# Four attentions with 16-wide heads rewritten: key-major scores, packed heads, expert weights loaded later

### What does this kernel compute?

```python
def _L1_xattn_ref(query, key, value, Wq, bq, Wk, bk, Wv, bv, Wo, bo):
    Q = (query @ Wq + bq).reshape(B, Lq, NHEAD, D_K).transpose(0, 2, 1, 3)
    ...
    scores = jnp.einsum('bhqd,bhkd->bhqk', Q, K) * scale
    attn = jax.nn.softmax(scores, axis=-1)
    context = jnp.einsum('bhqk,bhkd->bhqd', attn, V)
    ...
    return context @ Wo + bo
```

### What does the change do?

The four attentions of 16-wide heads go to a new function, `heads_of_16`; the first attention stays. A head now has 32 rows: its 16 dimensions twice, so that one product of the split keys' high part with [high queries; low queries] and one of the low part take the place of three; self is split in this way too. Scores by query serve the maxima alone. Then the negative maxima are transposed into two spare rows of the queries, and PE makes the scores again with keys as the output's partitions, already shifted by the maximum, four heads in four banks; ACT makes exponentials of four heads at a time, straight into the layout of the output product. The values have a column of ones, which gives the sums. In linear and rope (and raw) all other pieces go through one bank, and the program is unrolled over the sequences. The expert weights are loaded when the sorted experts begin.

```diff
-def mask_row(nc, core, tag, allow8, hidden, one_row, sb):
...
+def heads_of_16(nc, core, tag, kind, A, x, gate, xn, xnT, before, out=None):
...
+    self_, linear, raw, rope = [kind == k for k in ("self", "linear", "raw", "rope")]
+    CH, W, hd, wide = 4, 4 * TQ, 16, 32
+    nk = TQ if self_ else CK
+    wide_k = TQ if self_ else CK + 1
+    tiles = [(0, TQ)] if self_ else [(t * KT, KT) for t in range(3)]
+    NT = len(tiles)
+    kt = tiles[0][1]
+    scale = {"self": 0.25, "linear": 0.25, "raw": 1.0, "rope": 0.125}[kind]
+    S_BANKS, ST_BANKS, PIECE_BANKS, OUT_BANK = (0, 1), (2, 3, 4) if self_ else (2, 3, 4, 5), (5, 6) if self_ else (6,), 7
+    G = len(ST_BANKS)
+    PAIRS = 2 if self_ else 2 * CH
+    U = 1 if self_ else 2
+    ROUNDS = 2 if self_ else CH * CH * NT // G
+    NB = len(PIECE_BANKS)
+    KPARTS = 1 if self_ else CH
+
+    SLOTS_ = {"self": 8, "raw": 12}.get(kind, 16)
+    rounds_at = {0: 0, 4: 1} if self_ else {r: r for r in range(ROUNDS)} if raw else {4 * (r // 3) + r % 3: r for r in range(ROUNDS)}
+    scores_at = {"self": {1: 0, 3: 1}, "raw": {0: 0, 1: 1, 3: 2, 4: 3, 6: 4, 7: 5, 9: 6, 10: 7}}.get(kind, {2 * p: p for p in range(PAIRS)})
+    outputs_at = {"self": {3: (0, (0, 1)), 7: (0, (2, 3))}, "raw": {2: (-1, (3,)), 5: (0, (0,)), 8: (0, (1,)), 11: (0, (2,))}}\
+        .get(kind, {1: (-1, (3,)), 5: (0, (0,)), 9: (0, (1,)), 13: (0, (2,))})
+    copy_at = {"self": 0, "raw": 3}.get(kind, 2)
+    where = {"linear": {1: ["k0"], 2: ["m1"], 3: ["k1"], 4: ["T"], 5: ["k2"], 7: ["k3"], 8: ["B"], 9: ["q"], 10: ["m0"], 11: ["v0"],
+                        13: ["O"], 15: ["v1"]},
+             "rope": {0: ["k0"], 1: ["k1"], 2: ["m1"], 3: ["s0"], 4: ["T"], 5: ["s1"], 6: ["q"], 7: ["d0"], 8: ["B", "d1"], 9: ["r"],
+                      10: ["m0"], 11: ["d2"], 12: ["d3"], 13: ["O"], 14: ["v0"], 15: ["v1"]},
+             "raw": {1: ["q"], 2: ["m1"], 4: ["T"], 6: ["B"], 8: ["m0"], 9: ["O"]},
+             "self": {0: ["k"], 1: ["T"], 2: ["q"], 3: ["B"], 4: ["v0"], 6: ["m0"], 7: ["O"]}}[kind]
+    high_queries_at = {"linear": 10, "rope": 11, "raw": 1, "self": 3}[kind]
+    low_queries_at = {"linear": 11, "rope": 12, "raw": 1, "self": 4}[kind]
+    high_keys_at = {"raw": {2: 0, 4: 1, 6: 2, 8: 3}, "self": {1: 0}}.get(kind, {})
...
+    FIRST = -2
+    order = [(name, of(name, it)) for it in range(FIRST, B + 1) for k in range(SLOTS_) for name in where.get(k, []) if 0 <= of(name, it) < B]
+    number = {piece: i for i, piece in enumerate(order)}
...
+        key_high, key_low = [[sb(f"key_{part}{s}", [P, CH, wide_k], FP32R) for s in range(3)] for part in ("high", "low")]
+        v = [sb(f"v{s}", [kt, NT, H, wide]) for s in range(2)]
+        nm2 = [sb(f"nm2{u}", [TQ, CH // U, 4, wide], FP32R) for u in range(U)]
+        zero += [t[:] for t in v] + [t[:].bitcast(FP32) for t in nm2]
...
+            def query_parts(n):
+                queries_split(pool, n)
+                if n:
+                    pool.wait_ge(q_parts_ready, n)
+                g_.tensor_scalar(q_part[:], q_rest[:], second_half, None, ALU.mult).then_inc(q_part_ready, 1)
+                pool.wait_ge(q_part_ready, n + 1)
+                pool.wait_ge(q_first_ready, n + 1)
+                if n >= 3:
+                    pool.wait_ge(round_ready, ROUNDS * (n - 2))
+                g_.tensor_tensor(q_parts[n % 3][:], q_part[:], q_first[:], ALU.add).then_inc(q_parts_ready, 1)
...
+            def piece(name, n):
+                x_ = number[name, n]
+                bank, kind, i = bank_of(name, n), name[0], int(name[1:] or 0)
+                if x_ >= NB:
+                    pe.wait_ge(piece_read[x_ % NB], x_ // NB)
...
+                elif kind == "k":
+                    for k in range(KD):
+                        last = nc.tensor.matmul(bank[:, 0:CK], wk[:, k, i * P:(i + 1) * P], ctxT[n % CTX][:, k, :], start=k == 0, stop=k == KD - 1)
...
+                elif kind == "d":
+                    pe.wait_ge(k_sum_ready, KD * n + i // 2 + 1)
+                    last = nc.tensor.matmul(bank[:, 0:CK], twice[:, i % 2 * P:(i % 2 + 1) * P], k_sum[:, i // 2, :], start=True, stop=True)
...
+                elif kind == "m":
+                    pe.wait_ge(nm_ready, U * n + i + 1)
+                    for ch in range(CH // U):
+                        last = nc.tensor.transpose(bank[:, cut(ch)], nm2[i][:, ch, :, :].rearrange("q j r -> q (j r)").bitcast(FP32), ident[0:TQ, 0:TQ])
...
+                elif kind == "O":
+                    was_read(pe, "B", n)
+                    for ch in range(CH):
+                        last = nc.tensor.matmul(bank[0:TQ, 0:D], headsT[:, cut(ch)], wo[:, ch, :], start=ch == 0, stop=ch == CH - 1)
+                last.then_inc(piece_ready, 1)
+
+            def scores(n, p):
+                g = PAIRS * n + p
+                if p == 0:
+                    pe.wait_ge(q_parts_ready, n + 1)
+                    pe.wait_ge(q_marked_ready, n + 1)
+                if self_ or p % 2 == 0:
+                    pe.wait_ge(keys_ready, KPARTS * n + (1 if self_ else p // 2 + 1))
+                if g:
+                    pe.wait_ge(max_ready, g)
+                chunks, half = (range(CH), p) if self_ else ((p // 2,), p % 2)
+                for ch in chunks:
+                    for queries, keys, first in ((q_parts[n % 3], key_high[n % 3], True), (q_marked[n % 3], key_low[n % 3], False)):
+                        for j in range(2):
+                            rows = slice(wide * (2 * half + j), wide * (2 * half + j + 1))
+                            at = ch * TQ if self_ else 0
+                            last = nc.tensor.matmul(ps[0:TQ, S_BANKS[j], at:at + wide_k], queries[rows, ch, :], keys[rows, ch, :], start=first, stop=not first)
+                last.then_inc(scores_ready, 1)
+
+            def round_(n, r):
+                g = ROUNDS * n + r
+                if r % (ROUNDS // U) == 0:
+                    was_read(pe, f"m{r // (ROUNDS // U)}", n)
+                if self_:
+                    if g:
+                        pe.wait_ge(probs_ready, 2 * g - 1)
+                    rows_of = [[(2 * r + j, ch, 0, ST_BANKS[(2 * g + j) % G], ch * TQ) for j in range(2)] for ch in range(CH)]
+                else:
+                    if g:
+                        pe.wait_ge(probs_ready, g)
+                    rows_of = [[(u % 4, u // (4 * NT), u // 4 % NT, ST_BANKS[u % G], 0) for u in range(G * r, G * r + G)]]
+                for units, (keys, queries, first) in itertools.product(rows_of, ((key_high[n % 3], q_parts[n % 3], True), (key_low[n % 3], q_shifted[n % 2], False))):
+                    for j, ch, t, bank, to in units:
+                        at, rows = tiles[t]
+                        part = slice(wide * j, wide * (j + 1))
+                        last = nc.tensor.matmul(ps[0:rows, bank, to:to + TQ], keys[part, ch, at:at + rows], queries[part, ch, :], start=first, stop=not first)
+                last.then_inc(round_ready, 1)
+
+            def outputs(n, groups):
+                for i in groups:
+                    pe.wait_ge(probs_ready, EXPS * n + (i + 1) * EXPS // CH)
+                    if i == 0:
+                        if raw:
+                            pe.wait_ge(v_ready, n + 1)
+                        else:
+                            was_read(pe, "v0", n)
+                            if not self_:
+                                was_read(pe, "v1", n)
+                        if n:
+                            pe.wait_ge(heads_copied, n)
+                        else:
+                            pe.wait_ge(v_ones, 2)
+                    for t, (at, rows) in enumerate(tiles):
+                        for part in range(4):
+                            ch, j = (part, i) if self_ else (i, part)
+                            u = 4 * j + ch if self_ else 4 * NT * ch + 4 * t + j
+                            last = nc.tensor.matmul(ps[part * wide:(part + 1) * wide, OUT_BANK, cut(i)], v[n % 2][:, t, 4 * ch + j, :],
+                                                    probsT[0:rows, u, :], start=t == 0, stop=t == NT - 1)
+                    last.then_inc(heads_ready, 1)
...
+            for it in range(FIRST, B + 1):
+                for k in range(SLOTS_):
+                    if 0 <= it < B and k in rounds_at:
+                        round_(it, rounds_at[k])
+                    if 0 <= it + 1 < B and k in scores_at:
+                        scores(it + 1, scores_at[k])
+                    if k in outputs_at and 0 <= it + outputs_at[k][0] < B:
+                        outputs(it + outputs_at[k][0], outputs_at[k][1])
+                    for name, n in pieces(it, k):
+                        piece(name, n)
...
+            def exponentials(n, r):
+                g = ROUNDS * n + r
+                act.wait_ge(round_ready, g + 1)
+                if self_:
+                    if n and r == 0:
+                        act.wait_ge(heads_ready, CH * n)
+                    for j in range(2):
```

(173 more changed lines are left out.)

280 lines of the change are left out of this document (267 added, 13 removed).

### Where does the old version spend its time?

The page is one execution under the profiler, slowest core; times in us unless marked ns, Lnnn a source line. Parts: engine busy times, 40 slices in busy tenths (PEclk is TensorE's granted clock), DMA queues, the critical chain, the costliest instruction groups (busy, mean ns, idle before and its releaser), DMA issues. The chain is left out here.

```text
span 2314.1 us, 38160 instructions
## 1 busy us (share of the span) xinstructions
PE 1891.0 (82%) x12474; PEld 1444.7 (62%) x12474; DVE 1392.0 (60%) x2736; ACT 801.8 (35%) x2173; POOL 373.1 (16%) x338
## 2 busy tenths in 40 slices
PE   0599999984883929998699999996888596699987
PEld 0245555553662627777588888885776364488874
DVE  3456666655564256887566676666777223477772
ACT  1254455431441313444243343333344132243330
POOL 0000000000001123221122232222331102322210
PEclk9999999995895958999799999997989698699995
DMA  4000000005001120000111111102321601100000
GB/s 164 28 14 8 7 7 7 0 1 172 1 0 40 55 65 17 18 7 1 55 37 52 39 36 53 37 19 78 88 63 32 212 6 44 53 15 14 7 7 18
DMA packets 73645, 91.09 MB, mean 39 GB/s; under 512 B 12242, under 2 KB 61515, under 8 KB 73292
## 3 DMA queue, kind: packets, MB, share of 16 engines
q1 hardware_dynamic: 69644, 78.84, 11.1%
q0 software_dynamic: 3904, 11.01, 1.4%
HBM read 81.58 MB, written 8.26 MB: 39 GB/s over the span
## 5 line engine op out<-in xcount | busy, mean ns | idle before, releaser
L739 ACT ACTIVATE a_probs<-ps,a_nmax 112x375 f32<-112x375 f32 (+1 forms) x512 | 290.7, 571 | 371.8 <-DVE a_nmax L921 360.2
L906 DVE COPY a_probsT<-ps 125x336 f32<-125x336 f32 (+1 forms) x512 | 250.1, 499 | 143.2 <-PE ps L601 142.6
L601 PEld LDWEIGHTS ps<-ident,a_probs 112*125 112x125 f32 (+1 forms) x1536 | 228.9, 189 | 110.6 <-issue 87.7
L601 PE MATMUL ps<-ident,a_probs 112*125 112x112 f32 (+1 forms) x1536 | 257.6, 278 | 44.9 <-DVE a_probsT L906 44.9
L921 DVE TENSOR_REDUCE a_nmax<-ps 112x2 f32<-112x750 f32 (+1 forms) x256 | 238.7, 933 | 23.9 <-PE ps L640 10.2
L1271 PE MATMUL ps<-e_x_high,e_w_high 128*114 128x448 f32 (+1 forms) x432 | 160.7, 372 | 23.7 <-DVE e_down_low L1396 14.2
L638 PE MATMUL ps<-a_k_high,a_qm_high 128*112 128x376 f32 x384 | 163.0, 425 | 12.4 <-POOL a_k_low L514 9.8
L1273 PE MATMUL ps<-e_x_high,e_w_low 128*114 128x448 f32 (+1 forms) x432 | 159.3, 369 | 0.0
L1272 PE MATMUL ps<-e_x_low,e_w_high 128*114 128x448 f32 (+1 forms) x432 | 159.2, 369 | 0.0
L218 PE MATMUL ps<-ident,xn 112*128 112x112 f32 x144 | 29.2, 397 | 155.4 <-DVE xn L178 143.4
L503 POOL TENSOR_TENSOR a_qm_low<-a_q_low,a_mask 128x896 fp32r<-128x896 f32 x48 | 108.1, 2272 | 262.4 <-DVE a_q_low L889 262.4
(11 more groups left out here) (340 smaller groups left out, 3983.3 us busy)
## 6 DMA issues: line engine op xcount, KB each, us to landing
e_w_loaded<-in_L_ffn_W SPq DMA_DIRECT2D x36, 341.0 KB
e_up<-in_L_ffn_W SPq DMA_DIRECT2D x16, 512.0 KB, 7.4
e_down<-in_L_ffn_W SPq DMA_DIRECT2D x16, 512.0 KB, 8.9
a_cT<-in_ctxT SPq DMA_DIRECT2D x16, 375.0 KB, 3.0
e_down_loaded<-in_L_ffn_W SPq DMA_DIRECT2D x18, 228.0 KB
e_up<-in_L_ffn_w SPq DMA_DIRECT2D x8, 512.0 KB, 10.1
e_down<-in_L_ffn_w SPq DMA_DIRECT2D x8, 512.0 KB, 9.8
sorted_out<-e_rows POOLq DMA_DIRECT2D x28, 128.0 KB, 2.0
```

The lines of the kernel that those rows point to most:

```text
L601: last = nc.tensor.transpose(ps[0:kt, PT_BANKS[k % PTS], t * TQ:(t + 1) * TQ], probs[:, k % 4, at:at + kt], ident[0:TQ, 0:TQ])
L739: nc.scalar.activation(probs[:, k % 4, :], ps[0:TQ, k % 4, 0:nk], ACT.Exp, bias=nmax[:, p, k:k + 1], accum_out=sums[:, p, k:k + 1]).then_i ...
L906: nc.vector.tensor_copy(probsT[0:rows, k % 8, :], ps[0:rows, PT_BANKS[k % PTS], 0:NT * TQ]).then_inc(pT_copied, 1)
```

### How long did it take before?

| | before |
|---|---|
| time, median of 3 | 2314.84 us (2313.92 to 2315.8) |
| profiled execution, its own time | 2315.93 us |
| its span | 2314.1 us |
| mean granted PE clock, share of full speed | 0.904 |
| busy PE / DVE / ACT / POOL | 1891.0 / 1392.0 / 801.8 / 373.1 us |
| DMA in the slice of the span in which the weights for the layer after self are loaded (521 to 579 us) | 172 GB/s |

### What was predicted before the run?

PE and DVE, handing every head to each other, were both taken to bound the four attentions: 891 to 700 us, gaining about 190, less 45 given back, 145. Forecast 2170 us, range 2085 to 2265.

### Faster or slower?

New time over old: 1.080, so slower.

The changed kernel took 2494.62 us (median of 4 runs, 2482.99 to 2519.61) beside 2314.38 us before (4 runs): 1.080 times as long, 95% interval 1.071 to 1.088. It is 180 us slower; a gain of 145 us had been forecast. The profiled execution after has a span of 2491.2 us and a mean granted PE clock of 0.824 (before 2314.1 us and 0.904).

A forecast was written before the change was run, and what follows sets the result against it.

The forecast's parts named there:

- a gain of 145 us: Whole kernel: 190 us gained in the four 16-wide-head attentions, less 45 given back; faster given 0.9.
- The step that failed: Four attentions: estimated 23 us per sequence for linear, 27 rope, 18 raw, 12 self, for 700 us in place of 891.
- filling and draining: Each of the four attentions: 15 us more on top of its sequences' time.
- The estimate for the hand-overs: Hand-overs through one bank, included in the estimated 23 us per sequence for linear, 27 rope, 18 raw, 12 self.
- PE's sum: PE per linear sequence: 7 us scores by query, some 6 scores by key, about 8 pieces and outputs.
- its 0.89 us: First attention: four half-height score products took 0.89 us; 8 of these gave 7 us per linear sequence.
- the 61.6 us of copies: Linear attention: DVE copies behind the PE transposes go, 61.6 us of DVE; the maxima, 59.5 us, stay.
- Its own windows for the kernel before, 891 us: Four 16-wide-head attentions before the change: 159, 241, 213 and 278 us, 891 in all.
- The way to slower that was named: 32-row products do not overlap and one-bank gaps lower PE's clock: linear sequence 34 us, all near 2400; slower 0.08.
- The 30 us put down for loading the expert weights later: Expert stages: 8.4 MB no longer loads under attention, 49 us against some 34 available; 15 exposed, twice.
- the 172 GB/s of the forecast: Load rate taken from the profile page, putting 8.4 MB of expert weights at 49 us.
- The 15 us for zeroing and wider weights: Ahead of each attention: more zeroing and wider weights, about 15 us of the 45 given back.

### Why was the prediction wrong?

Three words are used below. A *piece* is one projection, transpose or output product of a sequence that goes through the shared PSUM bank; the *rounds* of an attention run from the start of its first to the start of its last score product by key (before: any score product); the *lead* is what stands ahead of them.

**The main cause.** All pieces of linear and rope share one PSUM bank, and that costs about 123 of the 180 us: with two banks, and nothing taken off PE, the kernel took 2371.44 us in place of 2494.62, and with the second bank taken away again, all else kept, 2501.94. In this program a projection, a transpose or an output cannot start before ACT or DVE has read the one before. Where linear starts, PE waited 1.31 us after each 2.87 us of product; with two banks the same four pieces ran with no gap in 7.88 us in place of 16.7, with the clock higher as well. PE was the bound before (busy 95 to 97% of linear's and rope's rounds at a clock of 0.99), so every wait put into its stream is time.

**The waits cost twice, through the clock.** In rope's rounds the same 2191 products kept PE busy 262 us at a granted clock of 0.73 with one bank and 222 us at 0.90 with two. Of the 58 us that two banks took off rope's rounds, 40 are these, and 18 are idle time of PE; in linear's rounds, at 0.89 and 0.92, PE had 18 us less idle time and was busy 3 us longer. The levels are 1.2 and 2.4 GHz; before, the mean of rope's rounds was 0.99 of the upper one. With one bank, and full-array products of 64 columns added whose results nothing uses, rope's clock rose to 0.97 and its rounds came every 33.6 us in place of 37.6 though PE did more. The Trainium skill, "TensorE: Matmul & The Clock Gate", section "A second HAM failure mode: psum-queue depth-cycling", tells of a kernel whose short idle times between groups of products, as it cycles through PSUM banks, made the clock go up and down; this trace agrees, as in rope's rounds the granted clock changed its level 24 times with one bank and 10 times with two.

**The step that failed.** The forecast put a linear sequence at 23 us, rope at 27, raw at 18, self at 12, with the hand-overs as a plain estimate, and 15 us more per attention for filling and draining. In the rounds the sequences came every 28.6, 37.6, 25.9 and 13.2 us on average: eight of each had been put at 640 us, and the rounds took 828. The estimate for the hand-overs was never worked out from a row: linear has 12 pieces per sequence and rope 17, and each has to be made, read and released before the next. Two more terms were too small, PE's own work and the leads, so that even with two banks the kernel is slower than before and not faster.

**PE's sum was too small.** For linear the forecast had 7 us of scores by query, 6 of scores by key and 8 of pieces and outputs, 21 in all, which left 2 of its 23 us for waits. In a stretch of linear's rounds at a clock of 1.00 (987 to 1017 us) the timeline after has these:

```profile
987.17 0.38 PE L1235 MATMUL ps<-a_key_high,a_q_parts 32*112 32x376 f32 x2
...
987.65 1.13 PE L1201 MATMUL ps<-a_wv,a_ctxT 128*125 128x256 f32 x4
...
988.86 0.28 PE L1254 MATMUL ps<-a_q_shifted,a_key_low 32*125 32x112 f32 x4
...
990.14 0.78 PE L1275 MATMUL ps<-a_probsT,a_v 125*32 125x112 f32 x24
990.86 1.53 PE L1186 MATMUL ps<-a_ctxT,a_wk 128*128 128x375 f32 x4
...
1006.69 2.04 PE L1183 MATMUL ps<-xnT,a_wq 128*128 128x112 f32 x16
...
1010.82 1.99 PE L1201 MATMUL ps<-a_wv,a_ctxT 128*125 128x256 f32 x8 [0.96 <-DVE a_q_shifted L1481]
...
1014.89 1.98 PE L1217 MATMUL ps<-a_wo,a_headsT 128*112 128x256 f32 x8
```

The packed scores are cheap: two products of 32 rows and 376 columns take 0.38 us side by side, four of 112 columns 0.28. (The forecast took its 0.89 us from a row of "x4" in the first attention as four products. The trace counts an fp32 product twice, 256 rows for self's 128 score products, so these were two; the scores came out cheaper than forecast all the same.) But four pieces of keys make 6.1 us, values 3.1, queries 2.0, the output projection 2.0 and the products with the probabilities 3.1: 16.3 us where 8 had been put down, and three kinds of transposes another 2.1. In all PE is busy 25.4 of the 29.9 us of that sequence and idle 4.5; by difference the scores took some 7 us, not 13. Before, PE was busy 199.7 us for eight sequences, 25.0 each. What the transposes gave back, the second scores and the doubled projections took. So PE, the bound, had nothing to gain in linear. The forecast counted the 61.6 us of copies that leave DVE as time, though DVE was busy 80% of those rounds and PE 95%: DVE's busy time did fall by 216 us in all, and it bought nothing there.

**The leads.** The pipeline is filled with the keys and queries of two sequences before the first round by key starts. The stretch ahead of the first round grew from 99.4 to 216.0 us over the four attentions, where the forecast had 60 for filling and draining. Its own windows for the kernel before, 891 us, hold 771.9 us of rounds, so some 119 us of filling and draining were in them already. Two banks take 46 us of the growth back. The other 70 us stay. The likely reason is the structure (two sequences ahead and more pieces for each), but no run here changed that, so it is not shown.

**Raw.** It is 25 us slower, 14 of them in the lead and 12 in the rounds, and its one bank carries only six pieces per sequence. PE was busy 93% of its rounds, at a clock of 0.55, where it had 0.90 before. With one product of 256 columns added ahead of each round, whose result nothing uses, the clock rose to 0.92 and the rounds were 11 us shorter with 68.6 us more for PE to do. So the lower level does cost raw time. The kernel's own products kept PE busy 190 us of the rounds at 0.55 and, by difference (180.3 - 68.6), some 112 us at 0.92; how much shorter the rounds would be with nothing added is open, and so is why their clock is low.

**What was right.** Self gained: 145.1 us in place of 169.1. Its pieces have two banks, and its clock was 0.95 in the rounds. One profile says that only roughly: in those of five other runs that leave self as it is, it took 138.7 to 159.2 us, always less than before. The copies left DVE, and the packed products overlap. The way to slower that was named, gaps in a one-bank hand-over that let the clock fall, was the one that came, with 0.08 for its chance. It had 34 us for a linear sequence, where 28.6 came, and all near 2400 us, where 2494.62 came. The other half of it, that the 32-row products would not overlap, did not come.

**What cost nothing.** The 30 us put down for loading the expert weights later did not come: the expert stages took 2.5 us more and 0.9 less. The first expert product after self came 34.8 us after the router's first product in place of 32.1. That product waits for all of the weights, so 8.4 MB had landed in less than those 34.8 us, at 240 GB/s or more (336 from 700 to 710 us, 373 from 710 to 722), and sorting takes nearly as long, 32.1 us before with the weights already there; the 172 GB/s of the forecast was the rate of a slice that was not all transfer. The 15 us for zeroing and wider weights hardly showed either: ahead of linear, raw and rope the first context transfer was issued 10.4, 6.0 and 15.2 us after the layer norm's square root, before 8.2, 6.0 and 15.6.

**Still open.** With two banks the kernel is 58 us slower than before (ratio 1.025, 1.021 to 1.030). By the profiles that is 70 us more in the leads, with 15 us less in the rounds.

### What carries over to other kernels?

Count the products and the bank hand-overs of the engine that bounds the stage before counting what leaves the others: here 216 us left DVE, and in linear PE's work per sequence stayed at 25 us. A bank saved for wider groups was paid here with the waits of what had to go through the bank that was left; in rope, where PE was the bound, its clock was lower with those waits as well, and one bank more was worth 123 us in all. A pipeline that runs two sequences ahead pays for that once in each phase, so in a kernel of several short phases the lead belongs in the sum.

### What did the hardware show that was not expected?

PE can be busy 93% of a stretch and be at the lower clock for nine tenths of it: the rounds of raw, of mostly 32-row products, at 0.55. Adding short products whose results nothing uses (64 columns, each with its own weight load) left those rounds busy 98% at 0.70, and the lead of raw, busy 58.1 of 60.9 us (55 of them without a break in the trace), at 0.50. Products of 256 columns in fp32 over the full array took the same rounds to 0.92 with PE busy 93%. So the busy share alone did not tell the clock.

The same code can be granted different clocks from run to run, and its time goes with them. The rounds of self, the same 1072 products in the changed kernel and in five of the experiments, took 95.1 us at a clock of 1.00, 99.1 at 0.95 (twice), 102.7 at 0.92, 110.0 at 0.84 and 113.2 at 0.82. A difference of some us in one stage of one profile is therefore to be read beside its clock.
